# Attention with routing: order of row maxima, deviations, route counts, ranks and router between the two tiles of a pair

## The diff under test

VectorE: two row maxima go ahead of the normalisation; the deviations go behind the output's low half; the end of the route choice becomes a function of its own, route_counts, which runs in the next even tile, as do the ranks taken from PSUM. TensorE: the transpose of h2, the router and the ranks all lie in even tiles, the ranks behind the projection, in the unused columns of Y. ScalarE and GpSimd follow: the two exponentials of the router part between the pair's tiles, normalise_x1 comes ahead of the last exponential and not the third, and weights runs in even tiles.

```diff
 ScalarE
+            exps(n, 0)
             if even and runs(n, 4):
                 h2_hi(e - 2)
-            exps(n, 0)
+            if not even and runs(n, 5):
+                router_exp(e - 2, 1)
...
             if runs(n, 1):
                 o_hi(n - 1)
-            if even and runs(n, 4):
-                router_exp(e - 2, 0)
             if ahead and even:
                 spread(n + 2, (t + 2) % 4, 0, e + 1)
-            if not even and runs(n, 3):
-                normalise_x1(e - 1, (t // 2 + 1) % 2)
             exps(n, 2)
...
+            if not even and runs(n, 3):
+                normalise_x1(e - 1, (t // 2 + 1) % 2)
             exps(n, 3)
             if even and runs(n, 0, TILES - 4):
                 keys_on(e + 1, 1)
             if even and runs(n, 4):
-                router_exp(e - 2, 1)
+                router_exp(e - 2, 0)
 GpSimd
-                if runs(n, 5):
+                if n == TILES - 1:
                     weights(eng, e - 2, n - 5)
             elif n >= 6:
+                weights(eng, e - 3, n - 6)
                 dispatch(e - 3, 0)
 VectorE, the choice
-            ... .wait()
-            eng.wait_ge(rank_mm, g + 1)
+            assert c.k == 6
+
+        def route_counts(g, par):
+
+            c = Chain(eng, r_dve, R_OPS * g + 17)
+            c.wait()
+            eng.wait_ge(rank_mm, g + 1)
...
 VectorE, the tile
-            if runs(n, 1):
-                normalise(m)
             if more:
                 row_max(n + 1, p2, 0)
                 row_max(n + 1, p2, 1)
-            if even and n >= 6:
-                place(e - 3)
-            if not even and n >= 3:
-                deviations(e - 1)
+            if runs(n, 1):
+                normalise(m)
             if not even and n >= 5:
                 route_probs(e - 2)
-            if even and n >= 4:
-                h2_lo(e - 2)
+            if even and n >= 6:
+                route_counts(e - 3, (e - 3) % 2)
             if more:
                 row_max(n + 1, p2, 2)
                 row_max(n + 1, p2, 3)
             if n >= 1:
                 o_lo(m)
             if even and n >= 4:
+                h2_lo(e - 2)
+            if not even and n >= 3:
+                deviations(e - 1)
+            if even and n >= 6:
+                eng.wait_ge(rank_mm, e - 1)
+            if n >= 1:
+                residual(m, tm, im, e if not even else e - 1)
+            if even and n >= 6:
+                take_ranks(e - 3, Y[:, D:D + 2 * NE])
+                place(e - 3)
+            if n >= 1:
+                moments(m, tm, e if not even else e - 1)
+            if even and n >= 4:
                 route_scores(e - 2)
             if not even and n >= 5:
                 route_choice(e - 2, (t // 2) % 2)
-            if n >= 1:
-                residual(m, tm, im, e if not even else e - 1)
-                moments(m, tm, e if not even else e - 1)
-            if not even and n >= 5:
-                take_ranks(e - 2, X)
+            if n == LAST:
+                route_counts(e - 2, (t // 2) % 2)
+                take_ranks(e - 2, X[:, 0:2 * NE])
 TensorE
                 scores(n1, t1, 2)
+            if even and runs(n, 4):
+                if runs(n, 6):
+                    eng.wait_ge(r_dve, R_OPS * (e - 3) + 7)
+                transpose_h2(e - 2)
             scores_t(n, t, 1)
             if more and n >= 1:
                 scores(n1, t1, 3)
-            if even and runs(n, 4):
-                router(e - 2)
             if runs(n, 1):
...
                 project_out(m)
+            if even and runs(n, 6):
+                ranks(e - 3, (e - 3) % 2, Y[:, D:D + 2 * NE])
             scores_t(n, t, 3)
             weigh(n, 2)
-            if not even and runs(n, 5):
-                ranks(e - 2, par, X)
+            if even and runs(n, 4):
+                router(e - 2)
             weigh(n, 3)
...
                 scores(n + 2, (t + 2) % 4, 0)
-            if not even and runs(n, 3):
-                if runs(n, 5):
-                    eng.wait_ge(p_dve, P_OPS * (e - 2) + 1)
-                transpose_h2(e - 1)
-            if runs(n, 0, TILES - 3):
                 scores(n + 2, (t + 2) % 4, 1)
```

More of the change, by code:

```diff
@@ L1244, in route_choice @@
             c.mark(eng.tensor_tensor(onehot[:, par], pk[:, par, :, 0:TOPK].unsqueeze(3).broadcast_to([P, 2, TOPK, NE]),
-                                     iota_e[:, 0:1, :].unsqueeze(1).broadcast_to([P, 2, TOPK, NE]), ALU.is_equal)).wait()
+                                     iota_e[:, 0:1, :].unsqueeze(1).broadcast_to([P, 2, TOPK, NE]), ALU.is_equal))
+            assert c.k == 6
+        def route_counts(g, par):
+            c = Chain(eng, r_dve, R_OPS * g + 17)
+            c.wait()
             eng.wait_ge(rank_mm, g + 1)
@@ L1250, in route_choice @@
             c.mark(eng.tensor_tensor(msum[:, 1 - par, 0, :], f(msum[:, par, 1, :]), f(mask_e[:, par, 1, :]), ALU.add))
-            assert c.k == R_OPS - 11
+            assert c.k == R_OPS - 17
         def take_ranks(g, bank):
             eng.wait_ge(rank_mm, g + 2)
-            v = bank[:, 0:2 * NE].rearrange("p (a x) -> p a x", a=2)
+            v = bank.rearrange("p (a x) -> p a x", a=2)
             if g >= 1:
@@ L1363, in _ @@
         route_choice(PAIRS - 2, 0)
+        route_counts(PAIRS - 2, 0)
         h2_lo(PAIRS - 1)
-        take_ranks(PAIRS - 2, SB[0])
+        take_ranks(PAIRS - 2, SB[0][:, 0:2 * NE])
         place(PAIRS - 2)
@@ L1369, in _ @@
         route_choice(PAIRS - 1, 1)
+        route_counts(PAIRS - 1, 1)
         weights(eng, PAIRS - 1, TILES - 2)
-        take_ranks(PAIRS - 1, SB[1])
+        take_ranks(PAIRS - 1, SB[1][:, 0:2 * NE])
         place(PAIRS - 1)
@@ L1509, in tile @@
                     eng.wait_ge(res_done, m)
+                if not even and runs(n, 7):
+                    eng.wait_ge(p_dve, P_OPS * (e - 3) + 1)
                 transpose_o(m)
@@ L1532, in tile @@
                 scores(n + 2, (t + 2) % 4, 0)
-            if not even and runs(n, 3):
-                if runs(n, 5):
-                    eng.wait_ge(p_dve, P_OPS * (e - 2) + 1)
-                transpose_h2(e - 1)
-            if runs(n, 0, TILES - 3):
                 scores(n + 2, (t + 2) % 4, 1)
         each_tile(tile)
+        ranks(PAIRS - 3, (PAIRS - 3) % 2, X[:, 0:2 * NE])
+        eng.wait_ge(p_dve, P_OPS * (PAIRS - 3) + 1)
+        transpose_h2(PAIRS - 2)
         eng.wait_ge(res_done, LAST)
@@ L1546, in _ @@
         transpose_h2(PAIRS - 1)
-        ranks(PAIRS - 2, 0, SB[0])
+        ranks(PAIRS - 2, 0, SB[0][:, 0:2 * NE])
         router(PAIRS - 1)
-        ranks(PAIRS - 1, 1, SB[1])
+        ranks(PAIRS - 1, 1, SB[1][:, 0:2 * NE])
         eng.matmul(TB[0][:, 0:NE], tri[:, 1, :], msum[:, 0, 0, :], start=True, stop=True).then_inc(cnt_mm, 1)
```

## What the kernel has to compute

```python
h = layernorm(x) * (1 + ca) + sa                       # modulation from silu(c) @ wmod
x = x + ga * attention(h)                              # 16 heads of 16, causal window of 64, in chunks of 64
h = layernorm(x) * (1 + cb) + sb
g, u = h @ rg_w.T, h @ ru_w.T                          # router, 16 experts
probs = softmax(abs(u * silu(g)))
idx = top_k(probs + extra_bias, 4)
w = (1 + probs * extra_scale)[idx]
y = sum over the 4 experts e of w_e * (silu(h @ Wg_e.T) * (h @ Wu_e.T)) @ Wd_e.T
z = (silu(h @ Sg.T) * (h @ Su.T)) @ Sd.T               # shared expert
x = x + gb * (y + z)
```

## The kernel as it stood

| | before |
|---|---|
| median of 3 runs | 558.54 us (558.34 to 561.42) |
| profiled execution, its time | 560.74 us |
| its span | 558.9 us |
| TensorE matmuls busy | 482.1 us (86%) |
| VectorE busy | 386.7 us (69%) |
| ScalarE busy | 297.4 us (53%) |
| GpSimd busy | 300.7 us (54%) |

### Profiler output for the unedited kernel

The page is one execution under the profiler, slowest core; times in us unless marked ns, Lnnn a source line. Parts: engine busy times, 40 slices in busy tenths (PEclk is TensorE's granted clock), DMA queues, the critical chain, the costliest instruction groups (busy, mean ns, idle before and its releaser), DMA issues. The chain is left out here.

```text
span 558.9 us, 12256 instructions
## 1 busy us (share of the span) xinstructions
PE 482.1 (86%) x3503; PEld 453.9 (81%) x3503; DVE 386.7 (69%) x1070; ACT 297.4 (53%) x768; POOL 300.7 (54%) x402
## 2 busy tenths in 40 slices
PE   3798889999989999997510588999999999999996
PEld 3588779998989889896410477999999999999996
DVE  6768634557687867767770989776776777784465
ACT  2578845656546565623442754565566555553331
POOL 7687521011463646357674999444444444447994
PEclk9999999999999999997555699999999999999999
DMA  8568895876554736232956533343443343447952
GB/s 225 145 176 220 249 255 150 226 212 161 171 145 117 204 112 178 75 94 78 331 166 227 186 100 99 123 139 122 124 140 122 122 140 121 133 150 267 411 197 76
DMA packets 64839, 93.46 MB, mean 167 GB/s; under 512 B 11938, under 2 KB 49938, under 8 KB 63430
## 3 DMA queue, kind: packets, MB, share of 16 engines
q1 hardware_dynamic: 52216, 52.66, 34.5%
q0 software_dynamic: 9440, 33.12, 15.9%
q10 hardware_dynamic: 3118, 6.89, 4.0%
HBM read 57.77 MB, written 38.21 MB: 172 GB/s over the span
## 5 line engine op out<-in xcount | busy, mean ns | idle before, releaser
L1809 POOL DMA_INDIRECT ys_scr<-h,ids_st x59 | 60.9, 1033 | 67.0 <-DVE h L1863 60.7
L148 POOL DMA_INDIRECT xs_scr<-h,slot_u x64 | 62.9, 983 | 55.1 <-PE TB L1409 26.7
L105 PE MATMUL GU<-gu_hi,xT 128*128 x316 | 83.8, 347 | 1.8 <-DVE xT L1843 1.8
L1733 ACT ACTIVATE aT<-HT 88x256 fp32r<-88x256 f32 (+1 forms) x95 | 37.8, 399 | 65.8 <-PE HT L1969 65.8
L105 PE MATMUL YP<-dn_hi,aT 88*128 x316 | 67.0, 304 | 4.6 <-DVE aT L1848 3.9
L1855 DVE TENSOR_TENSOR h_act<-GU,g_act 128x176 f32<-128x176 f32 (+1 forms) x95 | 35.2, 370 | 47.8 <-ACT g_act L1726 47.8
L1419 PE MATMUL O<-raw,prob 128*128 128x99 f32 x512 | 67.4, 278 | 0.4 <-ACT prob L1006 0.4
L1419 PEld LDWEIGHTS O<-raw,prob 128*128 128x128 f32 x512 | 62.5, 194 | 0.7 <-ACT prob L1006 0.6
L1006 ACT ACTIVATE prob<-TB 128x512 f32<-128x512 f32 x64 | 38.2, 597 | 46.3 <-PE TB L1409 45.6
L105 PEld LDWEIGHTS YP<-dn_hi,aT 88*128 88x128 f32 x316 | 47.5, 188 | 11.1 <-issue 7.7
L1726 ACT ACTIVATE g_act<-GU 128x176 f32<-128x176 f32 (+1 forms) x95 | 32.4, 341 | 42.5 <-PE GU L105 42.5
(11 more groups left out here) (270 smaller groups left out, 1243.5 us busy)
## 6 DMA issues: line engine op xcount, KB each, us to landing
x_st<-xs_scr SPq DMA_DIRECT2D x79, 144.0 KB
planes<-ys_scr POOLq DMA_DIRECT2D x8, 1024.0 KB, 17.0
dn_hi<-q_scr SPq DMA_DIRECT2D x24, 256.0 KB, 4.3
dn_hi<-k_scr SPq DMA_DIRECT2D x48, 128.0 KB, 3.8
q_scr<-raw SPq DMA_DIRECT2D x8, 512.0 KB, 3.8
k_scr<-raw SPq DMA_DIRECT2D x8, 512.0 KB, 5.0
raw<-in_egu SPq DMA_DIRECT2D x8, 352.0 KB
raw<-in_x SPq DMA_DIRECT2D x16, 128.0 KB, 4.0
```

The source lines that it names most:

```text
L105: mm = eng.matmul(out, a, b, start=(i + j == 0), stop=(i == len(pairs) - 1 and j == 2))
L148: eng.indirect_dma_start(T["xs_scr"], bass.IndirectOffsetOnAxis(ap=T["slot_u"][:, par, t % 2, k:k + 1], axis=0), T["h2"][:, row, :], None) ...
L1733: eng.activation(aT[0:rows, p2, 0, 0:k, :], HT[p2][0:rows, 0:k * P].rearrange("p (k x) -> p k x", k=k), ACT.Copy).then_inc(aT_hi, 1)
L1809: eng.indirect_dma_start(ys, bass.IndirectOffsetOnAxis(ap=ids_st[:, r:r + 1].bitcast(U32), axis=0), results(r % 8), None).then_inc(sent[q] ...
```

## Expected

TensorE's instruction order was taken to bound the attention stage. 558.5 - 6 (low-half wait) + 3 (odd tiles) + 2 (even tiles) + 0.5 (stage's end) = 558.0; it said 557.5 us, range 553.5 to 562.0.

## Timing with the edit

| | before | after |
|---|---|---|
| median | 560.32 us (558.1 to 576.01, 16 runs) | 565.47 us (560.5 to 578.3, 16 runs) |
| profiled execution, span | 558.9 us | 564.2 us |
| mean granted clock of TensorE | 0.946 | 0.935 |

A forecast was written before the change was run, and what follows sets the result against it.

The forecast's parts named there:

- The bound: Attention stage, 150 to 243 us: TensorE's own instruction order bounds it, busy 87.67 of 93.00 us.
- The gain of the steady tiles: Odd attention tiles: TensorE's wait for the low half mostly goes, 6 us at most; 3 and 2 us come back.
- The new wait for the exponential: Odd tiles: the last exponential stands behind ScalarE's late normalisation, so TensorE waits 0.5 us in each, 3 us in all.
- The term of the even tiles: Even tiles: maxima's transpose and projection wait for ScalarE's late high half, about 0.3 us in each, 2 us in all.
- ScalarE's high half: Even tiles: with key copies (1.14 us) behind the second exponential, ScalarE reaches it later than TensorE reaches its transpose.
- The way to the slower side: Odd tiles' exponentials wait 1.1 us, even tiles lose 0.7: 6.6 and 4.2 us return, about 563.5 us; over 1% slower 0.12.
- The end of the stage: Attention stage's end: rank counts follow the choice and the moments, delaying the last pairs' routing by perhaps 0.5 us.

## Afterwards

### Why the prediction was wrong

The prediction said 557.5 us, no change within 1%, with a range of 553.5 to 562.0; the kernel took 565.47 us against 560.32, ratio 1.0074. It started from 558.5 us, the median of three runs of the kernel before, where sixteen gave 560.32: of the 8 us by which it missed, 1.8 are that. The main cause of the rest is one stall with its aftermath. In tile 4 ScalarE's router exponential stood behind a copy of keys that waited 2.56 us for its DMA, VectorE's router scores and the next row maxima stood behind the exponential, TensorE idled 1.72 us, and its granted clock was then 0.53 for 11 us. With that exponential alone put ahead of the key copy the kernel took 560.93 us (ratio 1.0006), and the stretch of tiles 5 and 6 took 23.74 us in place of 29.32.

Point by point:

- **The bound was named rightly.** TensorE's list sets the pace in attention. In the kernel before, TensorE waited 6.2 us in six times for the output's low half, which VectorE formed behind the deviations and two late row maxima; after the change its longest gap at that place in a steady tile is under 0.1 us.
- **The gain of the steady tiles was undersized.** The prediction took away 6 us and gave back 3 for the last exponential behind the late normalisation and 2 for the even tiles, a gain of 1. Measured by stretches, tiles 1 to 5 and 7 to 15 gained 0.60 and 2.32 us, and 5 to 7, with the exponential put back, 0.10 (23.74 against 23.84): 3.0 us. The new wait for the exponential is of the size estimated (0.42 to 0.45 us against 0.5), but stands in four odd tiles and not in six, 1.7 us in all. The term of the even tiles was nearly right, 2 us: in five of them the scores ahead of the maxima's transpose take 0.56 us where they took 0.40, and the weighing ahead of the projection 1.09 where it took 0.88, 1.85 us in all. What makes the rest of the difference was not traced to single rows.
- **The step that failed is in the even tiles.** The prediction looked at what the router's new place does to ScalarE's high half, and let the moved router exponential and the moved scores pass without a term. It knew the key copy by its 1.14 us and took its input as present. In the trace of before the second key copy of tile 2 (at 107.75 us) had already waited 1.26 us for its keys, and nothing urgent stood behind it in that list. The change put the scores, and with them the row maxima, behind it, and it also made the keys of tile 4 be asked for 1.47 us later in the tile, since the later deviations delay a store that SyncE issues ahead of them. The price was 5.6 us: 1.9 of waiting and 3.7 of slower matmuls behind it.
- **The way to the slower side was named wrongly.** It was to come in small parts from every tile, to 563.5 us; it came in one tile, and then by the clock. By the Trainium skill, page "TensorE: Matmul & The Clock Gate", section "What's actually happening", the clock has two levels and recent activity of the engine decides between them, so that a throttled engine must earn the full one back. The trace agrees: 1.00 up to 134.7 us, 0.53 over the next 11 us though the engine was busy throughout, 1.00 after. The trace of before gave a hint of it. The waits of up to 1.2 us in its odd tiles left the clock at 1.00, but at the stage's end a wait of 2.08 us, which ended at 260.12 us, was followed by 0.50:

```profile
260.00:262.00 2.00, 1.88 (x9) 1.88 (x10) 1.42 (x6) 0.00 (x0) 1.40 (x6) 0.50 0.12 29
```

- **The end of the stage was undersized.** The prediction gave it 0.5 us for the counts behind choice and moments; it lost 1.62 us. In the last tile the routing of the last pairs is what the end waits for, and the change put deviations, residual and moments ahead of it, with a wait of VectorE for ScalarE's normalisation of 0.77 us among them. With the last tile's order put back alone, the stretch from the start of tile 15 to the stage's end fell by 3.2 us, from 45.41 to 42.23, below the 43.79 of before.

The account closes. With the exponential ahead of the key copy and the last tile in its old order, and all else of the change, the kernel took 557.49 us against 561.19 of before beside it, ratio 0.9952 (0.9924 to 0.998), by the ratio 2.7 us less. That this is close to the forecast of 557.5 us is luck: that forecast was for another kernel and from a lower start. What the change does in the steady tiles is a gain; its two costs lay where a steady tile is no model, in the tile whose keys share the DMA queue with weights and in the last one.

What stays open: how much of the spread between the runs of the changed kernel (560.5 to 567 us among those that count in the ratio) is this stall coming and going with the landing of the keys. Only one execution was traced. Their mean granted clocks fall with the time, from 0.945 at 560.67 us to 0.929 at 566.92, which fits but does not show it.

### What to carry to other kernels

Before an operation is moved behind another in an engine's list, look at what that other one waits for at its worst in the trace, a DMA above all, and follow who then waits in turn: a wait that cost nothing where it was can stop the bounding engine from its new place. Ask also which DMA issues the move delays, and what stands behind them in the queue's list. Put an operation that other engines wait for ahead of one that may wait for a load. Price the odd tiles, the one beside a bulk load and the last, from their own rows, and count a stall of TensorE with the slow matmuls that may follow it.

### What the runs showed of the hardware

- A stall of TensorE cost about three times its length: 1.9 us of waiting were followed by 3.7 us of loss at a granted clock of 0.53. With half of the expert weights loaded in tiles 5 and 7 in place of 3 and 4, a wait of 1.09 us was followed by a fall too, to 0.61 in the window from 156 to 160 us, while six waits of up to 1.2 us in the kernel before were not.
- Keys loaded right behind weight loads on SyncE's queue landed 5.2 to 6.2 us after their issue; with no weights ahead of them the same keys took 2.6 to 3.2 us, and the keys that then came behind the moved weights 5.6 to 7.1.
- The late router scores cost 5.6 us in one place (29.32 against 23.74 us for two tiles) where two row maxima stand ahead of the normalisation. Put alone into the kernel before, where the normalisation stands ahead of the maxima, they made TensorE wait in five tiles, 8.8 us in all, and cost 17 us (579.53 us, ratio 1.0309).
